# Query and key projections of a cross-attention in narrower products

## The edit

The projection function `xproj` now cuts the 512 columns of its result into pieces: two of 256 for a query projection, four of 128 for a key projection. Each piece goes through all four contraction tiles before the next one starts. What waits for the projection, and the copies out of the banks, are as before.

```diff
             def xproj(dst, m, h, n):
 
                 src = xt_r if m == "q" else ct_r
-                for kt in range(KT):
-                    ins = three(dst, lambda s: w_r[m][:, s, h, kt * P:(kt + 1) * P],
-                                lambda s: src[:, s, kt, n * HALF:(n + 1) * HALF], kt == 0, kt == KT - 1)
+                wide = 2 * P if m == "q" else P
+                for at in range(0, HALF, wide):
+                    for kt in range(KT):
+                        ins = three(dst[:, at:at + wide], lambda s: w_r[m][:, s, h, kt * P:(kt + 1) * P],
+                                    lambda s: src[:, s, kt, n * HALF + at:n * HALF + at + wide], kt == 0, kt == KT - 1)
                 return ins
```

## The computation

```python
def _L0_xattn_ref(hidden_states, key_value_states, attention_mask, position_bias, ln_weight, w_q, w_k, w_v, w_out):
    B, LQ, LK, D, H, DH = (2, 128, 128, 512, 32, 128)
    ...
    x = _rmsnorm(hidden_states, ln_weight)
    b, lq, _ = x.shape
    lk = key_value_states.shape[1]
    h_q = (x @ w_q.T).reshape(b, lq, H, DH)
    h_k = (key_value_states @ w_k.T).reshape(b, lk, H, DH)
    h_v = (key_value_states @ w_v.T).reshape(b, lk, H, DH)
    score = jnp.einsum('bqhd,bkhd->bhqk', h_q, h_k)
    score = score + position_bias[None]
    m = attention_mask[:, None]
    score = jnp.where(m, score, -jnp.inf)
    score = jax.nn.softmax(score, axis=-1)
    score = jnp.where(m, score, 0.0)
    attn = jnp.einsum('bhqk,bkhd->bqhd', score, h_v).reshape(b, lq, H * DH)
    out = attn @ w_out.T
    return hidden_states + out
```

## Where the time went without the edit

| | |
|---|---|
| median of two executions | 1056.97 us |
| the profiled execution's own time | 1057.16 us |
| its span in the profile | 1055.4 us |
| TensorE, products (PE) | 1022.8 us busy, 97%, 5428 instructions |
| TensorE, weight loads (PEld) | 852.1 us busy, 81%, 5428 instructions |
| VectorE (DVE) | 794.7 us busy, 75% |
| ScalarE (ACT) | 379.7 us busy, 36% |
| GpSimd (POOL) | 147.0 us busy, 14% |
| granted TensorE clock, mean | 0.994 of full speed |

### Profiler output for the unedited kernel

One profiled execution on the slowest core, in us unless ns is written; L12 is line 12 of the kernel. 1 busy time (PEld: TensorE's weight loads), 2 busy tenths in 40 slices (PEclk: granted clock), 3 DMA queues, 4 the chain that ended last, 5 costly groups with the idle time before them and its releaser, 6 DMA issues.

```text
span 1055.4 us, 16663 instructions
## 1 busy us (share of the span) xinstructions
PE 1022.8 (97%) x5428; PEld 852.1 (81%) x5428; DVE 794.7 (75%) x2721; ACT 379.7 (36%) x1151; POOL 147.0 (14%) x128
## 2 busy tenths in 40 slices
PE   8998998979999999999999999999999999999997
PEld 7876676768888888888888888888888888888884
DVE  7338878887887688778877887788678858885546
ACT  3127767553333333333333332333333333333331
POOL 2602213422000000011000000000000000001100
PEclk9999999989999999999999999999999999999999
DMA  7101101101221022012101210111011101200002
GB/s 255 61 21 41 51 11 42 40 31 53 66 63 40 14 65 72 21 39 61 60 13 43 55 60 13 42 55 60 13 42 55 60 13 55 65 8 1 1 1 80
DMA packets 33028, 48.63 MB, mean 46 GB/s; under 512 B 5056, under 2 KB 12224, under 8 KB 32960
## 3 DMA queue, kind: packets, MB, share of 16 engines
q1 hardware_dynamic: 30096, 46.67, 14.4%
q10 hardware_dynamic: 2864, 1.22, 0.4%
HBM read 45.78 MB, written 2.10 MB: 45 GB/s over the span
## 4 chain that ended last, share of the span: by engine, by line
PE 75%; DVE 13%; ACT 8%; issue 3%; DMA 0%; SPq 0%; DVEq 0%; ACTq 0%
PE bank L995 21%; PE bank L997 21%; PE bank L996 21%; ACT sc L465 5%; PE bank L1205 5%; PE bank L1216 4%; DVE pt L857 3%; DVE sc L771 1%; DVE r_q L883 1%; ACT sc L537 1%; DVE r_q L793 1%; PE bank L1003 1%; ACT kt L416 1%; DVE r_q L599 1%; ACT pt L427 1%
## 5 line engine op out<-in xcount | busy, mean ns | idle before, releaser
L857 DVE STREAM_TRANSPOSE pt<-sc 32x128 f32<-32x128 f32 x960 | 290.6, 303 | 14.3
L311 POOL TENSOR_TENSOR bm<-maskb,pb 128x512 f32<-128x512 bf16 x64 | 75.0, 1172 | 718.6 <-DVE nmx L838 694.5
L516 ACT COPY qt<-bank 128x512 f32<-128x512 f32 x64 | 37.6, 587 | 289.8 <-PE bank L997 289.8
L537 ACT ACTIVATE sc<-sc,nmx 128x128 f32<-128x128 f32 x256 | 99.8, 391 | 76.9 <-DVE nmx L838 76.9
L829 DVE TENSOR_TENSOR r_o<-bank,r_o 128x512 fp32r<-128x512 f32 x64 | 44.2, 690 | 93.6 <-ACT r_o L528 81.8
L995 PE MATMUL bank<-r_q,r_c 128*128 128x512 f32 x256 | 105.4, 412 | 1.0 <-DVE r_q L599 0.5
L995 PE MATMUL bank<-r_x,r_a 128*128 128x512 f32 x256 | 99.8, 390 | 1.5 <-ACT vals L442 0.8
L995 PE MATMUL bank<-r_q,r_o 128*128 128x512 f32 x256 | 100.8, 394 | 0.0
L997 PE MATMUL bank<-r_q,r_c 128*128 128x512 f32 x256 | 100.2, 391 | 0.0
L996 PE MATMUL bank<-r_q,r_c 128*128 128x512 f32 x256 | 100.2, 391 | 0.0
L995 PE MATMUL bank<-r_c,r_a 128*128 128x512 f32 x256 | 99.9, 390 | 0.0
(11 more groups left out here) (174 smaller groups left out, 1942.9 us busy)
## 6 DMA issues: line engine op xcount, KB each, us to landing
ring<-in_xv SPq DMA_DIRECT2D x32, 256.0 KB, 2.7
ring<-in_xq SPq DMA_DIRECT2D x32, 256.0 KB, 2.9
ring<-in_xk SPq DMA_DIRECT2D x32, 256.0 KB, 2.7
ring<-in_xo SPq DMA_DIRECT2D x32, 256.0 KB, 2.9
ring<-in_ctx_t SPq DMA_DIRECT2D x8, 256.0 KB, 2.6
pb<-in_pos SPq DMA_DIRECT2D x32, 64.0 KB, 2.4
out_x<-acc SPq DMA_DIRECT2D x8, 256.0 KB, 2.0
vals<-in_conv_w SPq DMA_DIRECT2D x2, 768.0 KB, 9.3
```

Source lines behind the costliest of these rows:

```text
L311: nc.gpsimd.tensor_tensor(bm[:, q % 2, :, :], maskb[:, HB * n:HB * n + HB, :], pb[:, h, :].unsqueeze(1).broadcast_to((P, HB, P)), ALU.add)\
L516: nc.scalar.copy(qt[:], J0[:, :]).then_inc(xq_sb, 1)
L537: nc.scalar.activation(t, t, ACT.Exp, scale=-1.0, bias=nmx[:, 0, b:b + 1], accum_out=sums[:, 0, b:b + 1]).then_inc(xs_exp, 1)
L857: ins = nc.vector.transpose(pt[j * SQ:(j + 1) * SQ, 0, :].rearrange("p (b q) -> p b q", b=HB)[:, :, i * SQ:(i + 1) * SQ], scb[i * SQ:(i + ...
```

## Expected

TensorE was taken to bound the kernel; 1057 us plus 237 us (216 key, 21 query) made 1294 us, or near 1233 us with cheaper steps. It predicted 1285 us, range 1230 to 1680 us.

## Timing with the edit

The edit cost 17.0% of the run time.

The change makes the kernel slower: a median of 1236.62 us (1236.22 to 1237.01, two executions) against 1056.97 us, a ratio of 1.1701 with a 95% interval of 1.1678 to 1.1725. That is 179.65 us more. The profiled execution took 1236.22 us, with a span of 1234.4 us and a mean granted clock of 0.997.

The account below looks back on a forecast made before the run.

Parts of the forecast that it names:

- TensorE is the bound, and added time there lengthens the kernel: Whole kernel: TensorE, busy 1022.8 of 1055.4 us, hardly waits in the cross-attention stage; every microsecond added there lengthens the kernel.
- At 512 columns the load is hidden, at 128 it can't be: Query and key projections: a weight load hides behind a 512-column product before it, but not at 128 columns, taking 0.11 us.
- A step of 0.127 us for the key products, 216 us in all: Key projections: 48 products at 0.127 us take 6.10 us, 3.38 more each, times 64 is 216 us.
- The lower of the prediction's two bounds: Both projections: at 0.11 us per key product and 0.121 us per query product, the kernel takes near 1233 us.
- A step of 0.127 us for the query products too, 21 us in all: Query projections: 24 products at 0.127 us take 3.05 us, 0.33 more each, times 64 is 21 us.
- The rival: Both projections: narrow rounded products cost 0.254 us, total near 1680 us, or 1590 at 0.227 us; together four chances in ten.

## Afterwards

### Why the prediction was right in its direction and its mechanism, and where its sizes were off

The main cause of the 179.65 us is the key projections' 128-column products: each must wait for its own 128 x 128 weight load, which takes 0.11 us, longer than 128 columns take to stream. With the keys alone in 128-column pieces the kernel took 1220.15 us, 162.5 us more than the kernel before run beside it. With the same products but loads of 64 weight columns in both projections, which leaves out half of each head's queries and keys, the time fell from 1236.62 to 1078.83 us.

1. *TensorE is the bound, and added time there lengthens the kernel.* Right. A stretch of query projection, key projection and value products grew from 6.56 to 9.31 us, TensorE had no gap in either, and 64 x 2.75 = 176 us of the 179.65 are that.

2. *At 512 columns the load is hidden, at 128 it can't be.* Right, and shown. From 512 to 256 moving columns the step fell from 0.227 to 0.12 us, so there it goes by the columns. With 64 moving columns in place of 128 the step at full clock stayed at 0.11 us, so here it doesn't. With 64 weight columns in place of 128 it fell to 0.06 us, so it goes by the load and isn't a fixed floor of a pair of instructions. The Trainium skill, page "TensorE: Matmul & The Clock Gate", section "LDWEIGHTS (loading the stationary operand)", gives a load the number of its columns divided by 1.2 in ns, whatever the contraction; worked out for 128 columns that is an estimate of 107 ns, and the measured step of 112 ns is near it. The same page's section "Back-to-back issue gap" gives about 81 ns a product at 128 columns in a stream of loads and products; here 112 ns were measured, and the measurement decides.

3. *A step of 0.127 us for the key products, 216 us in all.* This is the term that was mis-sized, by a misread row. The 0.127 us were the mean of the seven steps between the loads of eight passes of the value products, plain fp32, which follow the key projection. The first of these steps is a wait behind the last 512-column product, 0.23 us; the other six are 0.11 us each. In the kernel before, the first three of these loads, four from the third on, and the eight of the scores, which follow a 128-column pass:

```profile
573.52 0.53 PEld L1205 LDWEIGHTS bank<-pt,vals 128*128 128x128 f32 x3
...
573.86 0.53 PEld L1205 LDWEIGHTS bank<-pt,vals 128*128 128x128 f32 x4
...
574.64 0.97 PEld L1216 LDWEIGHTS bank<-kt,qt 128*128 128x128 f32 x8
```

   Each row ends 0.19 us after its last load starts, so the steps are (0.53 - 0.19) / 2 = 0.17 us with the first one in it, (0.53 - 0.19) / 3 = 0.113 us without it, and (0.97 - 0.19) / 7 = 0.111 us in the scores. Plain fp32 passes and rounded products thus pace alike, and the trace of the kernel before had the right step. Measured after the change were 0.112 us a step, 5.37 us a key projection against 2.72, or 64 x 2.65 = 170 us. The lower of the prediction's two bounds, from the 0.11 us between two loads at a restart, was the right one: the 1233 us worked out from it lie 4 us under the measured 1236.62, while the forecast of 1285 us lies 48 us over it. That the 4 us are so few is in part luck, as terms cancel: the value products (next point) give 10 us back, while the key and query parts cost 6 and 5 us more than at that bound and TensorE is idle for 3.5 us more.

4. *A step of 0.127 us for the query products too, 21 us in all.* Too dear as well, by the same row. The step is 0.12 us behind a first one of 0.22 us, a query part costs 2.98 against 2.72 us, and 64 x 0.26 = 17 us. The prediction had no term for what comes back in the part behind: its first step is 0.22 or 0.23 us behind a 512-column product and 0.11 or 0.12 us behind a narrow one. With only the query projections cut, the whole key projection behind them took 2.64 in place of 2.72 us, and the kernel 10.2 us more than before. With both cut, the value products behind the key projection take 0.96 in place of 1.12 us, which gives 10 us back.

5. *The rival: a narrow product of the rounded type loses its single pass and costs 0.23 to 0.25 us.* Wrong for both widths: 0.12 us at 256 columns, 0.11 us at 128 and, at full clock, 0.11 us at 64. It was given four chances in ten and stretched the range to 1680 us, for want of any narrow product of this type in the trace before. Most of the range's width hung on it, and the measured time lies 7 us above the range's lower end.

### What to carry to other kernels

In this kernel a product costs about the longer of its stream and its weight load. The load of 128 weight columns takes 0.11 us, so 512 and 256 moving columns hide it (0.227 and 0.12 us a step) and 128 or 64 do not: cutting one product into four then costs as many load times, 2.65 us for twelve products. Read a load's cost from the steps between single loads, not from its duration (0.19 us here, overlapped), and leave out the first step of a group, which can belong to a longer product before it: here the mean with that step was 0.127 us and the cost 0.11 us.

### What the runs showed of the hardware that was not expected

**The clock falls under a TensorE that the profile calls busy.** With key projections in 64-column products TensorE shows 10.00 of 10.00 us busy, and yet the granted clock fell from its upper level, 2.4 GHz, to its lower, 1.2 GHz, at 206.1 us, in the midst of its first such projection, each product behind a 128-column load. The step went from 0.11 to 0.214 us. From 235 to 1900 us the mean clock was 0.73, and the kernel took 2034.98 us where 0.11 us a step had promised 1579. With 128-column products behind the same loads the clock was 0.997 on average, though TensorE is as busy there (9.31 of 9.31 us in a query projection, key projection and value products). The Trainium skill, page "TensorE: Matmul & The Clock Gate", section "What's actually happening", says that recent activity of TensorE chooses between the two levels; the trace agrees in that the clock fell within the first of these projections, and the profile's busy share, full before the fall in that projection and after it, doesn't foretell it. This kernel was executed once.

**Two halves that cost 7 us more together than apart.** With both projections cut TensorE stops five times, once at each restart of its loop of six passes, about 126.6 us apart, with nothing to wait for in the profile. From the chain of waits of the kernel after (start, length) and its list of waits (total, times, longest):

```profile
469.53 1.46 issue
...
596.03 1.81 issue
...
722.69 1.79 issue
...
849.50 1.65 issue
...
975.99 1.48 issue
```

```profile
PE bank L997 <- issue: 8.2, 5, 1.8
```

Neither half alone has this group, nor has the kernel before. The run with weight loads of 64 columns, which has as many instructions as the kernel after but a loop pass of about 106 us, has it too:

```profile
PE bank L997 <- issue: 8.5, 5, 1.9
```

So the stops don't depend on how long the loads take; the number of instructions is what these two kernels share. The queue that brings instructions moved 82 packets of 16 KB in both of these kernels, 29 with the keys' half, 25 with the queries' and 23 before. When they came says more than how many: with the keys' half alone none started between 457 and 1091 us, five of the loop's six passes, while with both halves no 20 us went by without one, and the last before the stop at 596.03 us started at 595.47. So TensorE's instructions are brought in once with the keys' half and anew on each pass with both. A pass holds, by the products of a quarter, 2 x 8 x 112 = 1792 loads and products with both halves and 2 x 8 x 100 = 1600 with the keys' half. That this fetch causes the stops fits both kernels that have them but was not tried by itself: the run with 64-column pieces moved 101 such packets, through its loop too, and shows no such stops. Why it doesn't stays open.
